# A cross-attention and ternary FFN kernel: the FFN pipeline, the inverse roots, a transposing's place and four weight halves are rewritten

### Which function is being tuned?

```python
# B = 4, S = 512, DIM = 512, H = 16 heads of 128, hidden = 1408, N_IMG = 257, all float32
def xattn(x, context):
    img, txt = context[:, :257], context[:, 257:]
    q = rms_norm(x @ q_w + q_b, nq_s)
    k_txt, v_txt = rms_norm(txt @ k_w + k_b, nkt_s), txt @ v_w + v_b
    k_img, v_img = rms_norm(img @ ki_w + ki_b, nki_s), img @ vi_w + vi_b
    out = sdpa(q, k_txt, v_txt) + sdpa(q, k_img, v_img)
    return out @ o_w + o_b
act_quant = lambda x: clip(round(x * s), -128, 127) / s       # s = 127 / max(|row|)
weight_quant = lambda w: clip(round(w * s), -1, 1) / s        # s = 1 / mean(|w|)
bitlinear = lambda x, w: act_quant(x) @ weight_quant(w).T
def ffn(x):
    return bitlinear(silu(bitlinear(x, w1)) * bitlinear(x, w3), w2)
x = x + xattn(layernorm(x), ctx)
x = x + ffn(layernorm(x))
```

### What was edited?

The FFN is unrolled over its 16 tiles. Its two transposings per tile are made by DMA transposes on SyncE's queue and no longer by TensorE and ScalarE. Its buffers are doubled (`f_x`, `f_xq`, `f_h`, `f_hq`, `f_hqt`, `f_y`, `f_d`; four places for `f_xqt`), gate and up get six PSUM banks and down two. The clamping passes are left out, the rounding of the hidden row moves from VectorE to ScalarE, and the hidden row's maximum is one reduction over 1408 columns. The first tiles are normalised and scaled from slot 66 of the last core. The inverse roots are made by VectorE alone, from a shifted bit pattern and three Newton steps. The DMA transposing of the ternary weight is issued behind two more weight loads. In the first batch the high halves of the four o weight chunks are made by GpSimd, behind its second-half (k) tiles 9, 11, 13 and 14.

```diff
-                sp.wait_ge(s_tern, 2 * b)
-                sp.dma_start_transpose(f_turned.rearrange("p (m r) -> p m r", r=P), f_tern).then_inc(s_ttr, 16)
                 sp.wait_ge(s_qk, 32 * b + 20)
                 load(WK, 2)
                 load(WKI, 2)
-                sp.wait_ge(s_ttr, 16 * b)
-                sp.dma_start(ffn_t[w, :, :], f_turned).then_inc(s_tst, 16)
+                sp.wait_ge(s_tern, 2 * b)
+                sp.dma_start_transpose(f_turned.rearrange("p (m r) -> p m r", r=P), f_tern).then_inc(s_ttr, 16)
                 sp.wait_ge(s_qk, 32 * b + 24)
                 load(WK, 3)
                 load(WKI, 3)
+                sp.wait_ge(s_ttr, 16 * b)
+                sp.dma_start(ffn_t[w, :, :], f_turned).then_inc(s_tst, 16)
...
+            def turn_x(t):
+                sp.wait_ge(s_fxq, t + 1)
+                wait(sp, s_gu, 3 * (t - 3))
+                sp.dma_start_transpose(f_xqt[:, t % 4, :].rearrange("p (m r) -> p m r", r=P), f_xq[:, t % 2, :])\
+                  .then_inc(s_fxt[t % 4], 16)
+
+            def turn_hidden(t):
+                sp.wait_ge(s_hq, t + 1)
+                wait(sp, s_y, t - 1)
+                sp.dma_start_transpose(f_hqt[t % 2].rearrange("p (m r) -> p m r", r=P), f_hq[t % 2])\
+                  .then_inc(s_ht[t % 2], 16)
...
+            for t in range(TILES + 4):
+                if inside(t + FFN_AHEAD):
+                    turn_x(t + FFN_AHEAD)
+                if inside(t - 1):
+                    turn_hidden(t - 1)
+                if inside(t - 3):
+                    store_out(t - 3)
...
@@ gpsimd
+            def split_high(w, c):
+
+                col = split_wait(pool, w, c)
+                pool.tensor_scalar(split_target(made(w, c) - 1, 0), source(w, c)[0], sw[:, col:col + 1], None,
+                                   ALU.mult).then_inc(s_wph, 1)
...
-                    if j == 7:
-                        norm_root(rq, 2 * b + 1)
...
+                    if b == 0 and j in (9, 11, 13, 14):
+                        split_high(WO, (9, 11, 13, 14).index(j))
...
-                norm_root(rk, 2 * b + 2)
...
-                pool.tensor_scalar(f_xr, f_xr, MAGIC + 127.0, MAGIC - 128.0, ALU.min, ALU.max).then_inc(s_fxr, 1)
...
@@ scalar
                     if b == 0 and j == 11:
-                        split_high(WO, 0)
-                        split_high(WO, 1)
                         square_sum(WV, 0)
...
-                    for e in ((WV, 0), (WVI, 0), (WO, 2), (WO, 3), (WV, 1), (WVI, 1)):
+                    for e in ((WV, 0), (WVI, 0), (WV, 1), (WVI, 1)):
                         split_high(*e)
...
+            for t in range(TILES + 4):
                 if inside(t):
                     silu(t, 0)
                 if inside(t - 1):
-                    h_quant(t - 1)
+                    hidden_round(t - 1)
                 if inside(t):
                     silu(t, 1)
+                if inside(t - 1):
+                    hidden_whole(t - 1)
+                if inside(t):
                     silu(t, 2)
...
+                if inside(t + FFN_AHEAD + 1):
+                    x_norm(t + FFN_AHEAD + 1)
+                if inside(t - 3) and t - 3 < LAST_ADD:
+                    down_scaled(t - 3)
...
@@ vector
+            def inverse_root(y, x, r, w):
+
+                step(dve.tensor_scalar(r.bitcast(U32), x.bitcast(U32), 1, None, ALU.logical_shift_right))
+                step(dve.tensor_scalar(r, r, 0.9714 * 2.0 ** 63.5, None, ALU.mult))
+                step(dve.reciprocal(y, r))
+                for _ in range(3):
+                    step(dve.tensor_tensor(w, y, y, ALU.mult))
+                    step(dve.scalar_tensor_tensor(out=r, in0=w, scalar=-0.5, in1=x, op0=ALU.mult, op1=ALU.mult))
+                    step(dve.scalar_tensor_tensor(out=y, in0=r, scalar=1.5, in1=y, op0=ALU.add, op1=ALU.mult))
...
-                dve.tensor_scalar(f_h2, f_h, fhs[:, 1:2], MAGIC, ALU.mult, ALU.add).then_inc(s_hr, 1)
-                rwait(dve, s_hr, 2 * t + 1 + CR1)
-                dve.tensor_scalar(f_h2, f_h2, MAGIC + 127.0, MAGIC - 128.0, ALU.min, ALU.max).then_inc(s_hr, 1)
+            def hidden_scale(t):
+
+                dve.wait_ge(s_h, 3 * t + 3)
+                step(dve.tensor_reduce(fhm[:, 0, t:t + 1], f_h[t % 2], AX.X, ALU.max, apply_absolute_value=True))
...
@@ tensor
             pe.wait_ge(s_raw, NB * NU)
+            for t in range(TILES + 2):
                 if inside(t):
                     gate_up(t)
-                if inside(t + 1):
-                    x_turn(t + 1)
                 if inside(t - 2):
                     down(t - 2)
-                if inside(t - 1):
-                    h_turn(t - 1)
```

More of the change, by code:

```diff
@@ L208, in build @@
         w3t = fw[:, NK * F:2 * NK * F]
[L209 to L212, removed]
         f_sg = carve(F, F32)
-        f_h = carve(F, F32)
+        f_h = [carve(F, F32) for _ in range(2)]
         f_h2 = carve(F, F32)
[L216 to L219, removed]
+        f_y = [carve(512, F32) for _ in range(2)]
+        f_d = wide[:, 0:2, :]
+        f_hq = [pt_flat.bitcast(BF16)[:, r * F:(r + 1) * F] for r in range(2)]
+        f_hqt = [pt_flat.bitcast(BF16)[:, (2 + r) * F:(3 + r) * F] for r in range(2)]
         psum = pb("psum", [P, 8, 512])
@@ L249, in build @@
         s_clt = sem("last_image_keys_split")
-        s_whi = sem("weight_high_made")
+        s_whi = sem("weight_high_made_by_scalar")
+        s_wph = sem("o_weight_high_made_by_gpsimd")
         s_wlo = sem("weight_low_made")
@@ L316, in build @@
         s_xfirst = sem("first_x_mid_loaded")
[L317 to L322, removed]
+        s_xall = [sem(f"x_mid_of_{n}_loaded") for n in ("first_batches", "last_batch")]
+        s_lnf = sem("ffn_layernorm_factors_made")
         s_fxn = sem("ffn_x_normalised")
-        s_fxr = sem("ffn_x_scaled_copy_made")
+        s_fxm = sem("ffn_x_maximum_made")
+        s_fxs = sem("ffn_x_scale_made")
+        s_fxr = sem("ffn_x_rounded")
         s_fxq = sem("ffn_x_quantised")
-        s_fxt = sem("ffn_x_transposed")
-        s_fxe = sem("ffn_x_evacuated")
+        s_fxt = [sem(f"ffn_x_turned_in_place{r}") for r in range(4)]
         s_gu = sem("gate_up_multiplied")
@@ L330, in build @@
         s_h = sem("hidden_made")
-        s_hr = sem("hidden_rounding_steps")
+        s_hs = sem("hidden_scale_made")
+        s_hr = sem("hidden_rounded")
         s_hq = sem("hidden_quantised")
-        s_ht = sem("hidden_transposed")
-        s_he = sem("hidden_evacuated")
+        s_ht = [sem(f"hidden_turned_in_place{r}") for r in range(2)]
         s_y = sem("down_multiplied")
@@ L337, in build @@
         s_fy = sem("ffn_out_made")
-        s_fout = sem("ffn_out_stored")
+        s_fout = [sem(f"ffn_out_stored_from_place{r}") for r in range(2)]
         w_dram = [q_w, k_w, ki_w, v_w, vi_w]
@@ L504, in whole_before, with gate_bank, up_bank, down_bank @@
             return JOBS[b][n:k]
-        FA_PER, FC_PER, LNF_STEPS = 4, 7, 7
-        FFN_SLOT = 74
+        FFN_SLOT = 66
+        FFN_AHEAD = 3
+        LAST_ADD = TILES - 2
         STATS_SLOT, XN_SLOT = 66, 71
         def inside(t):
[L512 to L525, removed]
+            return 0 <= t < TILES
         LN_PARTS = [slice(0, TILES - NT), slice(TILES - NT, TILES)]
         def xrow(t):
-            return one(xall[:, bass.ds(t, 1), :])
+            return xall[:, t, :]
+        def gate_bank(f):
+            return bank[2 * f]
+        def up_bank(f):
+            return bank[2 * f + 1]
+        def down_bank(t):
+            return bank[6 + t % 2]
         block = ctx.enter_context(nc.Block())
@@ L742, in core @@
                         row(b, 3)
+                    if u == 40 and b == NB - 1:
+                        sp.wait_ge(s_qk, 32 * b + 16)
+                        sp.dma_start(x_first, x_mid[0]).then_inc(s_xfirst, 16)
                     if u in (36, 38) and b < NB - 1:
@@ L765, in _ @@
             sp.dma_start(w3t, ffn_t[1, :, :]).then_inc(s_fw[1], 16)
+            turn_x(0)
+            sp.wait_ge(s_pv, NB * H)
+            sp.dma_start(xall_b[:, 0:NB - 1], x_mid_b[:, 0:NB - 1]).then_inc(s_xall[0], 16)
+            turn_x(1)
             sp.wait_ge(s_op, 16 * NB - 8)
             sp.dma_start(w2t, ffn_t[2, :, :]).then_inc(s_fw[2], 16)
[L768 to L776, removed]
+            turn_x(2)
+            sp.wait_ge(s_res, 16 * NB)
+            sp.dma_start(xall_b[:, NB - 1], xres[:, :, :]).then_inc(s_xall[1], 16)
+            for t in range(TILES + 4):
[5 more added lines that the diff above has]
+                    store_out(t - 3)
+            for r in range(2):
+                sp.wait_ge(s_fout[r], 16 * (TILES // 2))
         @block.gpsimd
@@ L1128, in ffn_start @@
[L1128 to L1135, removed]
-            def x_norm(t):
-                if not t_is(t, 0):
-                    rwait(act, s_fxr, 2 * t)
-                src = x_first[:, t, :] if isinstance(t, int) and t < 3 else xrow(t)
```

(141 more changed lines are left out.)

213 lines of the change are left out of this document (50 added, 163 removed).

### What did one profiled run look like?

One profiled execution on the slowest core, in us unless ns is written; L12 is line 12 of the kernel. 1 busy time (PEld: TensorE's weight loads), 2 busy tenths in 40 slices (PEclk: granted clock), 3 DMA queues, 4 the chain that ended last, 5 costly groups with the idle time before them and its releaser, 6 DMA issues.

```text
span 1347.1 us, 22568 instructions
## 1 busy us (share of the span) xinstructions
PE 1209.7 (90%) x6487; PEld 631.6 (47%) x6503; DVE 1100.5 (82%) x2969; ACT 923.2 (69%) x2077; POOL 518.9 (39%) x1020
## 2 busy tenths in 40 slices
PE   4976289999998999999989999999999999968886
PEld 2465144444446744344467443444674444434443
DVE  5897669999658699997685999976858999678885
ACT  6999938876176578772775787726746877357774
POOL 1332115555123445551233455512343555224541
PEclk8987699999999999999999999999989999989999
DMA  9759569897746479988465799875556996910001
GB/s 353 274 213 392 207 221 198 188 211 145 214 163 181 188 198 194 219 157 217 185 166 214 191 193 219 157 199 194 159 238 169 208 188 126 301 48 31 23 31 40
DMA packets 347744, 249.60 MB, mean 185 GB/s; under 512 B 291153, under 2 KB 308177, under 8 KB 336370
## 3 DMA queue, kind: packets, MB, share of 16 engines
q1 hardware_dynamic: 347368, 248.22, 68.2%
q10 hardware_dynamic: 266, 0.08, 0.0%
HBM read 138.91 MB, written 36.86 MB: 130 GB/s over the span
## 4 chain that ended last, share of the span: by engine, by line
PE 37%; DVE 23%; issue 14%; ACT 7%; POOL 3%; DMA 2%; SPq 2%; DVEq 0%; POOLq 0%; ACTq 0%
PE psum L1799 12%; PE psum L1801 11%; PE psum L1800 11%; DVE ring L1632 4%; ACT ring L1095 4%; POOL snmax L865 2%; DVE ring L1616 2%; DVE qt L1740 2%; DVE qt L1711 1%; SPq L661 1%; PE psum L2028 1%; DVE qt L1738 1%; DMA ws<-w_split 1%; DVE xres L1582 1%; DVE acc_q L1427 1%
## 5 line engine op out<-in xcount | busy, mean ns | idle before, releaser
L1095 ACT ACTIVATE ring<-ring,snmax 128x257 f32<-128x257 f32 (+1 forms) x512 | 254.7, 499 | 108.7 <-POOL snmax L865 108.7
L1799 PE MATMUL psum<-xc,ws 128*128 128x255 f16 (+2 forms) x768 | 243.7, 317 | 41.0 <-issue 13.4
L1800 PE MATMUL psum<-xc,ws 128*128 128x255 f16 (+2 forms) x768 | 243.7, 317 | 0.0
L1801 PE MATMUL psum<-xc,ws 128*128 128x255 f16 (+2 forms) x768 | 243.4, 317 | 0.0
L1616 DVE CUSTOM_DVE_ANT_0 ring<-psum,rob,rq 128x257 f32<-128x257 f32 (+1 forms) x512 | 225.2, 477 | 3.0 <-PE psum L1801 3.0
L1632 DVE SCALAR_TENSOR_TENSOR ring<-ring,srp 128x257 f16<-128x257 f32 (+1 forms) x512 | 222.9, 480 | 0.4 <-ACT ring L1104 0.3
L865 POOL TENSOR_SCALAR snmax<-smax 128x2 f32<-128x2 f32 x256 | 85.3, 333 | 244.1 <-DVE smax L1616 243.9
L875 POOL TENSOR_SCALAR ring<-ring,srec 128x255 f16<-128x255 f32 x256 | 140.9, 550 | 25.1 <-DMA pt<-ring 0.9
L1104 ACT ACTIVATE ring<-ring,srp 128x257 f16<-128x257 f32 x256 | 127.7, 499 | 1.5 <-POOL srp L871 1.5
L1799 PEld LDWEIGHTS psum<-xc,ws 128*128 128x128 f16 x768 | 77.8, 101 | 83.0 <-issue 34.7
L1799 PE MATMUL psum<-pt,vt 128*128 128x512 f16 x256 | 97.0, 379 | 7.7 <-DMA pt<-ring 6.7
(11 more groups left out here) (260 smaller groups left out, 2583.0 us busy)
## 6 DMA issues: line engine op xcount, KB each, us to landing
ws<-w_split SPq DMA_DIRECT2D x50, 1024.0 KB, 6.3
ws<-w_split SPq DMA_DIRECT2D x60, 512.0 KB, 5.3
w_split<-ws SPq DMA_DIRECT2D x16, 1024.0 KB, 5.5
w_split<-pt SPq DMA_DIRECT2D x8, 1024.0 KB, 9.0
vt<-in_L_ffn_w_dram SPq DMA_DIRECT2D x8, 704.0 KB, 9.1
ffn_t<-vt SPq DMA_DIRECT2D x3, 1408.0 KB, 11.0
qt<-in_L_xattn_q_w_dram SPq DMA_DIRECT2D x8, 512.0 KB, 9.5
vt<-in_ctx_dram SPq DMA_DIRECT2D x4, 1024.0 KB, 6.0
```

The source lines that it names most:

```text
L1095: e = act.activation(exps(n)[:, c0:c1], exps(n)[:, c0:c1], ACT.Exp, bias=snmax[:, n % 8, k:k + 1], accum_out=ssum[:, n % 8, k:k + 1])
L1799: pe.matmul(dst, lh, rh, start=first, stop=False)
L1800: pe.matmul(dst, lh, rl, start=False, stop=False)
L1801: return pe.matmul(dst, ll, rh, start=False, stop=last)
```

### How fast was the old version?

| what | before |
|---|---|
| median of 3 runs | 1347.59 us |
| profiled execution, its time | 1348.93 us |
| profiled execution, its span | 1347.1 us |
| TensorE matmul busy | 1209.7 us, 90% |
| VectorE busy | 1100.5 us, 82% |
| ScalarE busy | 923.2 us, 69% |
| GpSimd busy | 518.9 us, 39% |
| mean granted TensorE clock | 0.969 |

### What did the forecast say?

The prediction took a loop through VectorE to set the FFN's 9.16 us tile period, with no engine full. Its sum was 1347.6 - 33 (FFN) - 9 (heads) + 1 (roots), about 1307 us; it predicted 1308 us, 1292 to 1327 us.

### Did it help?

New time over old: 0.9913, so faster.

The changed kernel takes 1335.77 us (median of 4 runs, 1334.08 to 1336.74) against 1347.71 us for the kernel before (median of 4 runs): a ratio of 0.9913, 95% interval 0.9896 to 0.9930, so 12 us faster. 1308 us was forecast, in a range from 1292 to 1327 us; the time lies outside it.

The account below looks back on a forecast made before the run.

Parts of the forecast that it names:

- nothing net: First head: o halves move work from a full ScalarE to GpSimd, but tiles 14 and 15 queue behind them; no gain.
- 33 us: FFN: from 168 us down to 134 us, first gate matmul to the end, 33 us less.
- a period of 7.5 us a tile: FFN: 7.1 us of TensorE and some 6.5 us of ScalarE per tile, with waits between; was 9.16 us.
- a drain of 17 us: FFN end: rounding, transposing, down matmuls and store behind the last gate take about 17 us.
- 8 us net: Heads of batches 1 to 3: later ternary transposing saves 9 us together; longer roots on VectorE give back 1 us.
- a help: Heads: GpSimd no longer making powers helps the later transposing free 3 to 4 us a batch, 9 us together.
- The way to the other side: FFN: down matmuls wait 4.4 us for transposing every tile; period 11.5 us, about 1366 us; slower by over 0.2%: 0.03.

Follow-up runs that it names:

- a later version: Changed kernel with halves back on ScalarE and bias adds at the start of the core (1300.1 us); with the hidden transposing issued first, 1293.9 us.

### Why was the prediction wrong?

**The main cause.** The change as a whole was worth 12 us and not 40 because it also slowed the first head by about 23 us: with the four o weight high halves put back on ScalarE and all else as changed, the kernel takes 1312.8 us in place of 1335.8 us. The same four halves on GpSimd, put into the kernel before with nothing else changed, make it 27.3 us slower (1373.2 us).

**The step that failed: "nothing net" for the o halves.** The prediction set the work taken off a full ScalarE against two k tiles queued behind the halves, and gave neither a price. It had no row for a half on GpSimd; that this engine is busy for 39% of the span says nothing of its queue in the first head. Two prices were missed. A tensor_scalar of 2048 columns into float16 takes 5.4 to 6.4 us on GpSimd, where ScalarE takes 2.0 us. And between an all-reduce and a tensor_scalar GpSimd stands idle for 5.8 to 9.4 us. The kernel before already showed such a stretch, 7.69 us marked "issue", ahead of its power in the first head (GpSimd's timeline of the kernel before):

```profile
118.48 2.26 POOL L811 TENSOR_TENSOR rq<-rq,minus_half 128x4 f32<-128x4 f32 x1 [7.69 <-issue]
```

The halves sit between all-reduces, so they meet both prices. The runs tell the two apart: one-column tensor_scalars at the same four places, with the halves on ScalarE, cost some 2 us (1315.2 us, in an interval that overlaps with that of 1312.8 us); plain copies about as long as the halves, which leave out the scaling and have no idle stretches, cost 11.2 us over short copies (1320.5 against 1309.3 us); the real halves, with both, cost 26.5 us over the short copies (1335.8 us). By itself the length is the larger price. About half of the 26.5 us comes only where the two meet; that each uses up the slack that would have covered the other fits this, but is not shown by a run of its own.

**How it reached the end.** The second o half ended at 163.7 us. The store of that chunk and the load of the next raw v chunk stand in one queue behind it, so that load was issued at 166.9 us and not at 139.8 us. ScalarE waited 17.6 us for it and had its sums of squares at 176.2 us. GpSimd was later still: behind the other two halves and an idle stretch of 5.8 us it came to the all-reduce of these sums at 187.5 us, which stands at 157.1 us with the halves back on ScalarE. The last splits need that all-reduce, TensorE waited 49.0 us for them and not 25.0 us, and the first core started at 205.5 us and not at 181.0 us.

**The FFN was nearly right.** 33 us were forecast, by a period of 7.5 us a tile, one tile's gate and up matmuls and a drain of 17 us. The period is 7.13 us, bounded by matmuls, and the new FFN alone takes the kernel from 1346.0 to 1317.0 us, 29.0 us. What is missing lies at the start and the end: of the 137.0 us from the first gate matmul on, 15 periods and one tile's gate and up matmuls are 112 us, so 25 us are left and not 17 us. Part of it is that the first two hidden tiles come late, as their transposing stands behind an x tile's in the queue; issued ahead of it, it saved some 6 us in a later version (1300.1 to 1293.9 us).

**The heads were right in sign and half the size.** 8 us net were forecast for the ternary transposing's new place and the roots without GpSimd; they gave 4.2 us (1317.0 to 1312.8 us). The step that failed was to add the two and to call the absence of powers a help. The new place alone costs 10.7 us, the new roots alone 14.3 us. In each of these heads GpSimd changes over once from its all-reduces to its elementwise work, whichever instruction is first to ask for it, and stands idle for about 7 us or more. With the powers and the old place that stretch lay beside TensorE's wait for weights (11.9 us in three batches), and only the weights were paid. With the new roots alone the stretch comes later and both waits are paid (12.5 and 10.5 us). With the new place alone the weights' wait goes, but the stretch, 11.3 to 11.9 us long there, costs 22.5 us. With both changes the weights' wait goes as well, and the stretch, now ahead of the bias adds, still costs TensorE 10.6 us. Moved to the start of the core, where GpSimd waits anyway, it costs TensorE none of this wait: 1300.1 us.

FFN and heads together, 29.0 + 4.2 us, less the 23.0 us of the halves, come to 10 us; 12 us were measured.

**The way to the other side did not happen.** The prediction feared that the down matmuls would wait for the hidden row's transposing in every tile. A hidden transposing of 1408 columns lands 3.6 us after its issue, not 4.4 us, and two tiles of lead cover it in the middle of the FFN.

The best kernel of these runs has the halves on ScalarE, the bias adds at the start of the core and the hidden transposing first in the queue: 1293.9 us, 4.0% faster than before (ratio 0.9600, 0.9584 to 0.9616). An all-reduce issued early added nothing that can be told (1293.4 us).

### What carries over to other kernels?

Before work is moved to an engine with a low busy share, find a row of that operation, with that output type, on that engine, and ask what stands in line behind it: here a 39% busy GpSimd made a half in 5.4 us or more for ScalarE's 2.0 us, held a load queue up by 27 us and came to its own last all-reduce 30 us late. Idle time marked "issue" is a price of its own; note which pairs of operations it stands between and put the change-over where the engine has nothing to do. Two waits that lie under one another must be removed together: removing or moving one of them alone can cost more than it saves.

### What did the runs show of the hardware?

GpSimd's change between an all-reduce and TENSOR_SCALAR or TENSOR_TENSOR work leaves it idle in either direction: in the heads of these kernels for 5.6 to 8.8 us ahead of the all-reduce and for 6.8 to 11.9 us ahead of the elementwise work. Casts stand on both sides without it. The trace has configuration instructions in GpSimd's queue at these places, two for each change (the line of the halves in the changed kernel, with two changes; the line of the casts has none):

```profile
L816 POOLq MODIFY_POOL_CONFIG  x4: 6/44/83, 127.1 to 148.9; - x4
```

The Trainium skill, GPSIMD Engine Reference, section Instruction dispatch, says that the first call to a freshly loaded kernel pays a load of about 6 us with no visible instruction. The trace agrees in kind, with 5.8 to 6.0 us ahead of the all-reduces of the changed kernel's first head, but it shows the time at one change after the other and not at a first call only, and more of it ahead of the elementwise work. One of the longest, 11.46 us, fell into a stretch in which the queue moved the ternary weight and two weight chunks; that the traffic lengthens it was not tried.

A copy of 2048 columns from float32 to float16 takes GpSimd 1.89 us, the tensor_scalar over the same columns 5.44 us, near three times as long. The same page, section Elementwise — side-by-side cycle accounting, gives 1.03 cycles per element for short bodies with one input, which at its 1.2 GHz is an estimate of 1.8 us for 2048 columns. The copy agrees; the tensor_scalar with a scalar per partition and a float16 output does not.
